# Plain tiles put between the kept ones in the second and third chunk of the cosine stage

### What is the reference?

```python
h = jnp.maximum(_layernorm(x, axis=-1), 0.0)
...
    deg = jnp.clip(adj.sum(axis=1), 1.0)
    dis = deg ** (-0.5)
    adj_norm = dis[:, None] * adj * dis[None, :]
    diffusion = adj_norm @ x - x
    norms = jnp.maximum(jnp.linalg.norm(x, axis=-1), COS_EPS)
    sim = x @ x.T / (norms[:, None] * norms[None, :])
    attn = jax.nn.softmax(beta * sim * adj, axis=1)
    return diffusion + jax.nn.sigmoid(alpha) * (attn @ x - x)
```

### Which lines change?

In the first chunk the order stays. In the second and third, the plain tiles, which came after all kept ones, are put between them: in the second chunk two kept tiles and then a plain one, eight times over; in the third one kept and one plain tile by turns. The turned tiles are spread over the result as before: one after every third tile of the second chunk, one after every tile of the third. The fourth chunk has no kept tile, and its order comes out as before. So S S S X (five times, with P in place of S toward the end) becomes S S P X in the second chunk, and S X S X ... P X P X becomes S X P X in the third.

```diff
             made = [t for t in range(T) if kind(c, t) == "S"]
             plain = [t for t in range(T) if kind(c, t) == "P"]
-            made = made[:R] + plain + made[R:] if c == 0 else made + plain
+            if c == 0:
+                made = made[:R] + plain + made[R:]
+            else:
+                kept, n = made, len(made) // len(plain)
+                made = []
+                for k, t in enumerate(plain):
+                    made += kept[k * n:(k + 1) * n] + [t]
             if c == C - 1 and len(turned) <= len(made):
```

### Where does the old version spend its time?

The page is one execution under the profiler, slowest core; times in us unless marked ns, Lnnn a source line. Parts: engine busy times, 40 slices in busy tenths (PEclk is TensorE's granted clock), DMA queues, the critical chain, the costliest instruction groups (busy, mean ns, idle before and its releaser), DMA issues.

```text
span 638.6 us, 18567 instructions
## 1 busy us (share of the span) xinstructions
PE 611.6 (96%) x8009; PEld 531.9 (83%) x8009; DVE 525.0 (82%) x717; ACT 330.8 (52%) x550; POOL 250.0 (39%) x266
## 2 busy tenths in 40 slices
PE   6999999999999999999997799998999999999996
PEld 6789899999999988888883576776777778888995
DVE  6889999999999967451534697997999789998997
ACT  3470223143242551210204778889887887878780
POOL 4889979678597151000002202554441032000000
PEclk9999999999999999999998799999999999999999
DMA  6983999999996004799988596998997299999993
GB/s 155 104 78 23 105 107 107 106 91 92 104 92 60 0 2 63 124 154 199 135 131 179 161 206 162 295 296 267 285 308 218 57 224 305 225 214 175 204 204 107
DMA packets 151095, 97.83 MB, mean 153 GB/s; under 512 B 111344, under 2 KB 136048, under 8 KB 151024
## 3 DMA queue, kind: packets, MB, share of 16 engines
q0 software_dynamic: 33840, 65.02, 58.4%
q1 hardware_dynamic: 117184, 31.80, 28.1%
HBM read 105.19 MB, written 37.75 MB: 224 GB/s over the span
## 4 chain that ended last, share of the span: by engine, by line
PE 70%; DMA 14%; DVE 6%; issue 5%; ACT 3%; POOL 2%; DVEq 0%; SPq 0%; ACTq 0%; POOLq 0%
PE ps L994 13%; DMA masks<-adjT 12%; PE ps L908 9%; PE ps L905 9%; PE ps L910 9%; PE ps L1007 8%; PE ps L1009 7%; PE ps L1010 7%; PE ps L966 4%; DMA scratch<-adj 2%; DVE stage L1414 1%; PE ps L864 1%; DVE stage L1441 1%; POOL rstd L478 1%; ACT adj L784 1%
## 5 line engine op out<-in xcount | busy, mean ns | idle before, releaser
L1007 PE MATMUL ps<-cbuf,stage 128*128 128x129 f16 x1008 | 179.2, 221 | 10.1 <-DVE stage L1432 9.3
L1009 PE MATMUL ps<-cbuf,stage 128*128 128x128 f16 x1008 | 179.3, 223 | 0.0
L1010 PE MATMUL ps<-cbuf,stage 128*128 128x129 f16 x1008 | 179.0, 220 | 0.0
L905 PE MATMUL ps<-gbuf,wt 128*128 (+1 forms) x688 | 121.1, 219 | 0.8 <-DVE wt L1224 0.8
L908 PE MATMUL ps<-gbuf,wt 128*128 (+1 forms) x688 | 121.2, 223 | 0.0
L910 PE MATMUL ps<-gbuf,wt 128*128 (+1 forms) x688 | 121.0, 218 | 0.0
L994 PE MATMUL ps<-gbuf 128*128 128x512 f16 x480 | 118.6, 384 | 1.9 <-ACT wt L768 1.9
L1007 PEld LDWEIGHTS ps<-cbuf,stage 128*128 128x128 f16 x1008 | 97.9, 97 | 23.8 <-DVE stage L1432 11.9
L1224 DVE SCALAR_TENSOR_TENSOR wt<-ps,disd,adj 128x1024 f32<-128x1024 f32 x86 | 109.1, 1280 | 5.3 <-ACT ps L653 0.7
L966 PE MATMUL ps<-stage,adj 128*128 128x256 f16 x1024 | 112.1, 273 | 0.1
L966 PEld LDWEIGHTS ps<-stage,adj 128*128 128x128 fp8e5 x1024 | 100.0, 98 | 12.0 <-DVE res L1319 0.3
(11 more groups left out here) (169 smaller groups left out, 1126.0 us busy)
## 6 DMA issues: line engine op xcount, KB each, us to landing
scratch<-adj POOLq DMA_DIRECT2D x48, 512.0 KB, 5.2
adj<-adjT POOLq DMA_DIRECT2D x64, 256.0 KB, 9.9
masks<-adjT POOLq DMA_DIRECT2D x10, 1024.0 KB, 9.2
adj<-masks POOLq DMA_DIRECT2D x40, 256.0 KB, 4.9
res<-x SPq DMA_DIRECT2D x4, 512.0 KB, 6.5
adj<-adjT POOLq DMA_DIRECT2D x1, 2048.0 KB, 20.5
out<-res SPq DMA_DIRECT2D x3, 512.0 KB, 4.8
adj<-scratch SPq DMA_TRANSPOSE x48, 5.7
```

Source lines behind the costliest of these rows:

```text
L905: pe.matmul(acc(fb, r, A), high[:, w], G[:, 0:A], start=t == 0 and isinstance(k0, int) and r % BK == 0, stop=False, skip_group_check=True)
L1007: pe.matmul(acc(4, r, A), hi, hp[:, st.t, 0:A], start=first and r % BK == 0, stop=False, skip_group_check=True)
L1009: pe.matmul(acc(4, r, D), hi, hp[:, st.t, A:A + D], start=False, stop=False, skip_group_check=True)
L1010: mm = pe.matmul(acc(4, r, A), lo, hp[:, st.t, 0:A], start=False, stop=False, skip_group_check=True)
```

### How fast was the old version?

| | us |
|---|---|
| median of 3 runs | 641.98 |
| lowest and highest run | 640.83, 642.22 |
| the profiled execution, its own time | 640.51 |
| its span in the profile | 638.6 |
| PE (TensorE matmul) busy in the span | 611.6 (96%) |
| DVE (VectorE) busy | 525.0 (82%) |
| ACT (ScalarE) busy | 330.8 (52%) |
| POOL (GpSimd) busy | 250.0 (39%) |

### What was predicted before the run?

The prediction took TensorE to set the pace in the second and third chunk, with only 2.9 us of waits for VectorE to gain and a 5.0 us chain fitting beside 5.3 us; hence no change, 642.0 us, range 639.3 to 645.0.

### What happened to the run time?

About level: a run takes 0.5% more time than it did.

| | before, us | after, us |
|---|---|---|
| median (12 runs each, on the same chip) | 641.5 | 644.32 |
| lowest and highest run | 639.34, 655.59 | 642.74, 645.8 |
| the profiled execution, its own time | 640.51 | 645.51 |
| its span in the profile | 638.6 | 643.6 |

The kernel became slower: the ratio of the new time to the old is 1.005, with a 95% interval of 1.0036 to 1.0063, some 3 us. The forecast of no change (642.0) missed; its range (639.3 to 645.0) holds the time.

The account below looks back on a forecast made before the run.

Parts of the forecast that it names:

- forecast of no change: Whole kernel: time stays at 642.0 us, range 639.3 to 645.0; within 0.2% had chance 0.48.
- No instruction was added or became slower: Second and third chunk: the change removes and adds no instruction; ScalarE's split differs by 0.1 us between plain and kept tiles.
- The link it warned of: VectorE's queue: a plain tile's low half waits behind a following kept tile's, and that behind two ScalarE splits; 4.7 us.
- Its price of about 0.4 us for each of eight plain tiles: Third chunk: each of eight plain tiles stalls TensorE about 0.4 us if clearing work eats the 0.3 us margin.
- its strongest rival, 645 us: Third chunk: VectorE's clearing work eats the 0.3 us margin, plain tiles stall TensorE; slower by over 0.2%: chance 0.30.
- the clearing work on VectorE: Around chunk starts: VectorE clears away the sums of the chunk before, which could eat the 0.3 us margin.
- from a free buffer: Chain of splits and low halves, counted from a free buffer: 1.05 + 1.15 + 1.28 + 1.22 = 4.7 us, near 5.0 with hand-overs.
- 5.3 us of TensorE work: Third chunk: one similarity group and two weighings, 4.05 us, plus another group, 1.29; the chain just fits beside it.
- At most the 2.9 us could go, and most belongs to the chunk starts.: TensorE's waits for VectorE, 425 to 580 us, total 2.9 us; most belongs to chunk starts, which keep their kept tiles.
- the later stores would not matter: Third chunk: its last kept tiles are stored later, but turned tiles needing them come well into the fourth.
- more evenly spread mask loads buy nothing: Second and third chunk: VectorE was not seen waiting for a DMA, so the relief buys nothing on the path.

### Why the prediction of no change missed, and what cost the time

**The main cause.** The order in VectorE's queue. Once a plain tile is followed by a kept one, the plain tile's low half stands behind the kept tile's low half, which waits for that tile's high half on ScalarE, which waits for its exponential, which waits for its similarity group on TensorE. In the second chunk four tiles (two kept, a plain one, a turned one) make a period. In it this chain took 7.19 us beside 6.63 us of TensorE work, and the period grew from 9.39 to 9.96 us; the chunk took 80.9 us in place of 77.95. With the low half of the plain tile put first in VectorE's queue, and the tiles in the new order, the period was 9.39 us, the chunk 75.97 and the kernel 637.81 us (0.9921 of the time before, interval 0.9892 to 0.9950). With that swap in the second chunk alone the kernel took 641.06 us (641.75 before in the same rounds), and the chunk 76.54.

**What the prediction had right.** No instruction was added or became slower. The link it warned of, low half behind low half behind two splits, is the one that cost the time. Its price of about 0.4 us for each of eight plain tiles was near the 0.56 us that the period shows. That its strongest rival, 645 us, came so near to the measured 644.32 is in part luck: it put these stalls in the third chunk and made them depend on the clearing work on VectorE. They came in the second chunk, every 9.96 us also from 488 to 508 us, where VectorE had no such work; and the new order also saved about 2 us at that chunk's start (below), which the rival did not count.

**The step that failed: where the chain begins.** The prediction counted the chain of two splits on ScalarE and two low halves on VectorE "from a free buffer", 4.7 us in four instructions, about 5.0 with hand-overs, against 5.3 us of TensorE work. The four took about what it said (4.5 us, from 481.06 to 485.60 us in one period), but no free buffer started them. In ScalarE's queue the plain tile's high half stands behind the kept tile's exponential, and ScalarE sat idle for 2.06 us until that tile's similarity group ended. So the similarity group (about 1.5 us to its end) and the exponential (1.21 us) belong to the chain, and it is 7.2 us long. The plain tile's mask, which its high half needs as well, came not far ahead: it ended at 480.83 us, 0.2 us before the high half began, and in the next period 0.75 us before (490.26 and 491.01).

VectorE kept to the order of its queue too: it sat idle for 1.21 us until 483.18, though the plain tile's high half was done at 482.10, and took that tile's low half only after the kept tile's. The Trainium skill, "TensorE: Matmul & The Clock Gate", section "Architectural detail: the array is 16× 32×32, not 1× 128×128", states that ScalarE's and VectorE's queues are strictly first in, first out. This trace agrees, with those 1.21 us.

**The wrong chunk.** The prediction placed the stall in the third chunk, where kept and plain tiles take turns. With the chain counted right, the work beside it has to be counted from the same group. In the third chunk each kept and each plain tile is followed by a turned one, so the stretch holds two weighings more and the chain no link more: three groups and four weighings, 2 x 4.05 + 1.29 = 9.4 us, and 7.2 us fits with ease. The groups there stayed 4.04 us apart. With the new order in the third chunk alone the kernel took 641.37 us (641.34 before in the same rounds), and TensorE's only stall in the chunk was 1.7 us at its first plain tile, where ScalarE comes late from copying the sums, for which it waits 2.62 us.

**"At most the 2.9 us could go, and most belongs to the chunk starts."** The prediction held that the chunk starts keep their kept tiles and so their waits. The bound was fair, that was not. With the low half of the plain tile first, the second chunk was 1.98 us shorter than before the change, so the stalls at its start went as well. In the kernel before, TensorE waited 1.7 us for kept tiles in this place (436 to 457 us), most of it so:

```profile
440.15 1.28 DVE L1420 SCALAR_TENSOR_TENSOR adj<-wt,sc,adj 128x1024 f16<-128x1024 f32 x1 [1.94 <-ACT adj L784]
441.36 1.22 DVE L1432 TENSOR_TENSOR stage<-adj 128x2048 f16<-128x2048 f16 x1
...
442.63 0.23 PE L1007 MATMUL ps<-cbuf,stage 128*128 128x129 f16 x1 [1.27 <-DVE stage L1432]
```

The masking of the second kept tile stood behind the low half of the third, which waited 1.94 us for its high half on ScalarE. In the new order the third of these tiles is a plain one, and its mask, which stands there now, needs only the exponential: VectorE waited 0.76 us for it, and TensorE 0.2 us in the whole chunk. That this order saved the time is read from the traces; no run tested it by itself.

**The DMA.** That the later stores would not matter holds: with the third chunk changed alone, VectorE waited for no transposing load. In the one trace of the whole change SyncE's queue stayed at the transposing loads until 631.29 us, against 619.85 before, VectorE waited 0.3 us for one of them at the very end, and the fourth chunk was 0.7 us longer (49.90 against 49.20, up to the last two tiles). That does not recur: in the four other traces with the new order in the third chunk this stretch took 49.09 to 49.20 us.

That more evenly spread mask loads buy nothing fits the medians, but one thing speaks for a gain that is not shown. With the third chunk in its old order, VectorE waited 9.7 and 4.4 us for one mask load of that chunk in two of three traces; with the new order, where the kept tiles come 8 us apart and not 4, it did so in none of five. That this is why the highest of twelve runs was 655.59 us before and 645.8 after remains open.

### What carries over to other kernels?

When tiles of two kinds are mixed, write down for each engine's queue what stands in front of each instruction, and follow the chain until it meets the engine that sets the pace; only from there can it be set against that engine's work in one period. A stall that comes once in each period can point to such an order: here one swap in VectorE's queue turned a change of ratio 1.005 into one of 0.992, and another on ScalarE made it 1.019. The Trainium skill, "Perfetto Trace Analysis", section "Identifying Performance Opportunities", says that the same gap repeating can mean too few buffers. In this case TensorE's gap came eight times in the second chunk (once 1.2 us, then 0.3 to 0.4) and went without a buffer being added.

### What was not expected?

Putting the plain tile's high half ahead of the kept tile's exponential in ScalarE's queue was meant to shorten the chain by 1.0 us. Instead the period grew to 11.0 us and the kernel took 655.69 us: ScalarE began this high half at 471.35 and at 482.36 us, after 2.98 us of waiting for the plain tile's mask each time, and the exponential stood behind it, although its similarity group had ended at 481.41 us. The mask had been nearly as late as the exponential all along, so little was to be gained there. And the mixed order can be faster than the sorted one: 637.81 us with the swap in VectorE's queue, of which the two chunks show 2.2 us. In that execution the first chunk also ended 1.8 us earlier than before, with the same instructions; in the eight traces of these kernels its end lies from 434.34 to 437.38 us, so this may be scatter.
